# Norm floor from the transposed variance, the norm products in two parts, and other filler counts

### What does this kernel compute?

```python
h = _L0_tok_ref(x, L0_tok_w, L0_tok_b, 16)
h = jnp.concatenate([h, txt], axis=1)
h = h + attention(_layernorm(h))
# feed-forward, on hidden_states = _layernorm(h)
def _l2norm(x):
    n = jnp.sqrt(jnp.sum(x * x, axis=-1, keepdims=True))
    return x / jnp.maximum(n, 1e-12)
q = (hidden_states @ Wq.T + bq).reshape(b, s, H, QD)      # H = 8, QD = 64
mu = jnp.mean(q, axis=-1, keepdims=True)
var = jnp.mean((q - mu) ** 2, axis=-1, keepdims=True)
q = (q - mu) / jnp.sqrt(var + 1e-05) * ln_g + ln_b
q0, q1 = (q[..., :HALF], q[..., HALF:])
s0 = jnp.einsum('bshq,eq->bshe', _l2norm(q0), _l2norm(keys0))
s1 = jnp.einsum('bshq,eq->bshe', _l2norm(q1), _l2norm(keys1))
# top 16 of each list, top 16 of their sums, softmax, experts, sum
```

### What does the change do?

`norms_ps` becomes two steps. `normsA` makes the floor from one product, the transpose of the variance (plus eps) that ScalarE now also writes to the new `vars_`, in place of four products with the squares, and the first two of the four norm products. `normsB` makes the other two. In the loop, and for tile 9, `normsB` stands behind the head products `at_ps`; in the other places it stands behind the step named in the list. VectorE's floor and maximum wait for `normsB` where they waited for `norms_ps`. `sq` no longer waits for the norms of the tile before. Filler counts rise or fall in some twenty places outside the loop. The other hunks, left out, are of the same two kinds (the pair of norm steps placed, filler counts).

```diff
--- before.py
+++ after.py
...
@@ -154,6 +154,7 @@
         hn2s = sb("hn2s", [P, D])
         sqs = sb("sqs", [P, CH, P])
         sigmas = sb("sigmas", [ONE_ROW + 1, P])
+        vars_ = sb("vars_", [NH, P])
         vTs = sb("vTs", [P, CH, P])
         vsqs = sb("vsqs", [P, CH, P])
         floor_n = sb("floor_n", [P, NH])
...
@@ -422,13 +423,19 @@
                               kbd[:].rearrange("p a b -> p (a b)"), start=True, stop=True)
                 last.then_inc(S["scores_ps"], 1)
 
-            def norms_ps(t, *prior):
+            def normsA(t, *prior):
                 pe.wait_ge(S["vsq"], t + 1)
                 empty(pe, prior)
-                for c in range(CH):
-                    mm(small[:, 3, 2 * c:2 * c + 2], sqs[:, c, :], i8[:, 0, 0:2], start=True, stop=True)
+                mm(small[:, 3, 0:NH], vars_[:], ident[0:NH, 0:NH], start=True, stop=True)
+                for c in range(CH // 2):
                     last = mm(small[:, 3, 8 + 4 * c:12 + 4 * c], vsqs[:, c, :], i4[:], start=True, stop=True)
-                last.then_inc(S["norms_ps"], 1)
+                last.then_inc(S["normsA"], 1)
+
+            def normsB(t):
+                pe.wait_ge(S["vsq"], t + 1)
+                for c in range(CH // 2, CH):
+                    last = mm(small[:, 3, 8 + 4 * c:12 + 4 * c], vsqs[:, c, :], i4[:], start=True, stop=True)
+                last.then_inc(S["normsB"], 1)
 
             def inner_ps(t, *prior):
                 pe.wait_ge(S["hn2T"], t + 1)
...
@@ -508,6 +515,7 @@
             at_ps(0, "pos", 0)
             wg()
             ot_ps(0, "v", 0)
+            warm(3, wide[:, 0, :], "at", 0)
             pe.wait_ge(S["ld_wo"], 16)
             attn_ps(0, "hnT", 0)
             warm(7, wide[:, 0, :], "at", 0)
...
@@ -540,8 +548,9 @@
             pe.wait_ge(S["ld_dn"], 16 * len(DOWN_LOADS))
             pe.wait_ge(S["gsc"], 1)
             inner_ps(0, "vsq", 0)
-            norms_ps(0, "hnT", 2)
+            normsA(0, "hnT", 2)
             qk_ps(2, "scores", 0)
+            normsB(0)
             hn2T_ps(1, "ngm", 0)
             v_ps(2, "ot", 1)
             conv1()
...
@@ -732,8 +757,9 @@
             kt1(7, "ktA3", 6)
             inner_ps(5, "vT", 10)
             for i in range(13, 23):
-                norms_ps(i - 3, "outc", i - 9)
+                normsA(i - 3, "outc", i - 9)
                 at_ps(i - 1, "pos", i - 1)
+                normsB(i - 3)
                 hist1(i - 7, "hs2", i - 8)
                 kt2(i - 6)
                 ot_ps(i - 1, "v", i - 1)
...
@@ -753,10 +779,11 @@
                 v_ps(i, "sq", i - 2)
                 kt1(i - 5, "ktA3", i - 6)
                 inner_ps(i - 7, "vT", i - 2)
-            norms_ps(20, "outc", 14)
+            normsA(20, "outc", 14)
             kt2(17)
+            normsB(20)
             at_ps(22, "pos", 22)
-            warm(7, hist[:, 0, :], "hs2", 15)
+            warm(11, hist[:, 0, :], "hs2", 15)
             ot_ps(22, "v", 22)
             scores_ps(20, "at", 22)
             attn_ps(22, "ngm", 20)
...
@@ -821,15 +854,16 @@
             inner_ps(18, "vT", 23)
             warm(18, mid[:], "sq", 23)
             hist2(20, "hs1", 19)
+            warm(5, mid[:], "sq", 23)
             out_ps(18, "ngm", 23)
             hist1(20, "hs2", 20)
             inner_ps(19, "gelu", 18)
-            warm(16, mid[:], "sq", 23)
+            warm(23, mid[:], "sq", 23)
             out_ps(19, "outc", 18)
             inner_ps(20, "gelu", 19)
             kt1(21, "ktA3", 20)
             inner_ps(21, "gelu", 20)
-            warm(4, mid[:], "sq", 23)
+            warm(6, mid[:], "sq", 23)
             kt2(21)
             kt3(21)
             warm(4, mid[:], "sq", 23)
...
@@ -846,11 +880,11 @@
             warm(3, mid[:], "sq", 23)
             kt2(23)
             kt3(23)
-            warm(5, mid[:], "sq", 23)
+            warm(8, mid[:], "sq", 23)
             hist2(22, "hs2", 21)
             hist1(22, "hs2", 22)
             out_ps(21, "outc", 20)
-            warm(17, mid[:], "sq", 23)
+            warm(20, mid[:], "sq", 23)
             hist1(23, "hs1", 22)
             hist2(23, "hs1", 23)
             inner_ps(23, "gelu", 22)
...
@@ -997,11 +1031,11 @@
 
             def sq(t):
                 act.wait_ge(S["qc_ps"], t + 1)
-                reuse(act, S["norms_ps"], t)
                 A(sqs[:].rearrange("p c i -> p (c i)"), mid[:], ACT.Square).then_inc(S["sq"], 1)
 
             def sigma(t):
                 act.wait_ge(S["var_ps"], t + 1)
+                A(vars_[:], small[0:NH, 3, :], ACT.Identity, bias=eps[0:NH, :])
                 A(sigmas[0:NH, :], small[0:NH, 3, :], ACT.Sqrt, bias=eps[0:NH, :]).then_inc(S["sigma"], 1)
 
             def vT(t):
...
@@ -1665,12 +1699,12 @@
                                        ALU.mult).then_inc(S["nm3"], 1)
 
             def flo(t):
-                dve.wait_ge(S["norms_ps"], t + 1)
-                V.tensor_scalar(floor_n[:], small[:, 3, 0:NH], TINY, TINY * EPS, ALU.mult, ALU.add).then_inc(S["flo"], 1)
+                dve.wait_ge(S["normsB"], t + 1)
+                V.tensor_scalar(floor_n[:], small[:, 3, 0:NH], TINY, None, ALU.mult).then_inc(S["flo"], 1)
 
             def ngm(t):
                 dve.wait_ge(S["flo"], t + 1)
-                dve.wait_ge(S["norms_ps"], t + 1)
+                dve.wait_ge(S["normsB"], t + 1)
                 reuse(dve, S["nstd"], t)
                 V.tensor_tensor(norm2[:], small[:, 3, NH:NH + LISTS].rearrange("p (h l) -> p h l", l=2),
                                 floor_n[:].rearrange("p (h o) -> p h o", o=1).broadcast_to([P, NH, 2]),
...
```

More of the change, by code:

```diff
@@ L61 @@
 hn hnT_ps hnT qk_ps v_ps neg pos exp qk v at_ps at ot_ps ot attn_ps ln2s ln2a std2 rs2 nm2 yn yg h2
-ln3s ln3a std3 rs3 nm3 hn2 hn2T_ps hn2T qc_ps sq var_ps sigma vTb_ps vT vsq scores_ps norms_ps flo ngm nstd nrec
+ln3s ln3a std3 rs3 nm3 hn2 hn2T_ps hn2T qc_ps sq var_ps sigma vTb_ps vT vsq scores_ps normsA normsB flo ngm nstd nrec
 scores topa0 topa1 resta0 resta1 topb0 topb1 idxa0 idxa1 idxb0 idxb1 idx_f shd shm cells es besta brest bestb blast
@@ L553, in _ @@
             warm(4, fifth[:], "bclT", 0)
-            norms_ps(1, "sigma", 1)
+            normsA(1, "sigma", 1)
             ot_ps(2, "sq", 1)
+            normsB(1)
             attn_ps(2, "ngm", 1)
@@ L580, in _ @@
             qk_ps(4, "at", 3)
-            norms_ps(2, "sigma", 2)
+            normsA(2, "sigma", 2)
             v_ps(4, "sq", 2)
+            normsB(2)
             scores_ps(2, "pos", 4)
@@ L600, in _ @@
             scores_ps(3, "at", 4)
-            norms_ps(3, "outc", 0)
+            normsA(3, "outc", 0)
+            warm(3, fifth[:], "ktA3", 1)
             hist2(1, "hs1", 0)
+            normsB(3)
             attn_ps(4, "ngm", 3)
@@ L611, in _ @@
             inner_ps(2, "gelu", 1)
+            warm(2, fifth[:], "ktA3", 1)
             hn2T_ps(4, "outc", 1)
@@ L622, in _ @@
             qk_ps(6, "scores", 4)
-            norms_ps(4, "hnT", 6)
+            normsA(4, "hnT", 6)
             kt1(2, "ktA3", 1)
+            normsB(4)
             v_ps(6, "ot", 5)
@@ L631, in _ @@
             attn_ps(6, "ngm", 4)
+            warm(2, fifth[:], "ktA3", 2)
             hist2(2, "hs1", 1)
@@ L642, in _ @@
             kt3(3)
+            warm(2, hist[:, 0, :], "hs1", 2)
             at_ps(7, "pos", 7)
@@ L648, in _ @@
             attn_ps(7, "sigma", 5)
+            warm(2, fifth[:], "ktA3", 3)
             hist2(3, "hs1", 2)
@@ L655, in _ @@
             v_ps(8, "ot", 7)
-            norms_ps(5, "hn2T", 6)
+            normsA(5, "hn2T", 6)
             vTa_ps(6, "vsq", 5)
+            normsB(5)
             out_ps(3, "ngm", 5)
@@ L662, in _ @@
             var_ps(6, "hn2T", 7)
+            warm(3, fifth[:], "ktA3", 3)
             ot_ps(8, "sq", 6)
@@ L670, in _ @@
             qk_ps(9, "scores", 6)
-            norms_ps(6, "hnT", 9)
+            normsA(6, "hnT", 9)
             warm(8, fifth[:], "ktA3", 3)
             v_ps(9, "sq", 7)
+            normsB(6)
             var_ps(7, "ngm", 6)
@@ L680, in _ @@
             kt1(4, "ktA3", 3)
-            warm(3, hist[:, 0, :], "hs1", 3)
+            warm(9, hist[:, 0, :], "hs1", 3)
             kt2(4)
@@ L687, in _ @@
             kt3(4)
-            norms_ps(7, "hn2T", 8)
+            normsA(7, "hn2T", 8)
             vTa_ps(8, "vsq", 7)
+            normsB(7)
+            warm(3, hist[:, 0, :], "hs1", 3)
             qc_ps(8, "v", 10)
@@ L701, in _ @@
             hn2T_ps(9, "yn", 10)
-            norms_ps(8, "hn2T", 9)
+            normsA(8, "hn2T", 9)
             vTa_ps(9, "vsq", 8)
+            normsB(8)
             hnT_ps(11, "ngm", 8)
@@ L712, in _ @@
             inner_ps(4, "vsq", 9)
-            norms_ps(9, "sigma", 9)
+            normsA(9, "sigma", 9)
             at_ps(11, "pos", 11)
+            normsB(9)
             hist1(5, "hs1", 4)
@@ L778, in _ @@
             at_ps(23, "neg", 23)
-            norms_ps(21, "sigma", 21)
+            normsA(21, "sigma", 21)
```

(16 more changed lines are left out.)

### What did one profiled run look like?

How to read it: one execution, slowest core, us unless ns; L and a number is a source line. 1 busy time by engine, 2 the same in 40 slices (tenths; PEclk the granted TensorE clock), 3 DMA queues, 4 the chain that set the end, 5 groups by cost and what they waited for, 6 DMA issues and landing times.

```text
span 736.7 us, 19887 instructions
## 1 busy us (share of the span) xinstructions
PE 646.4 (88%) x5653; PEld 500.3 (68%) x5653; DVE 654.6 (89%) x5536; ACT 512.9 (70%) x958; POOL 338.4 (46%) x470
## 2 busy tenths in 40 slices
PE   4798999878888989899999999999999897988776
PEld 3577677657766767677777777777777675765554
DVE  1547899999999999999999999999999999899961
ACT  4776775878776577778778778678678675456531
POOL 2113543545545335653653653653643635235644
PEclk9998999999999879989889889889889898699987
DMA  7300000000000000000000000000000000000000
GB/s 183 124 1 1 2 2 6 5 1 5 6 3 1 3 1 1 5 7 2 4 6 4 3 6 4 4 5 6 1 5 6 2 5 1 5 6 5 1 6 12
DMA packets 9928, 8.44 MB, mean 11 GB/s; under 512 B 2389, under 2 KB 8762, under 8 KB 9690
## 3 DMA queue, kind: packets, MB, share of 16 engines
q1 hardware_dynamic: 9818, 7.16, 3.5%
HBM read 5.63 MB, written 1.52 MB: 10 GB/s over the span
## 4 chain that ended last, share of the span: by engine, by line
DVE 43%; PE 22%; issue 12%; ACT 12%; POOL 6%; POOLq 0%; ACTq 0%; DVEq 0%
DVE idx L1701 7%; DVE rest L1691 7%; DVE top L1686 5%; DVE ohlo L1804 5%; PE wide L421 4%; POOL qks L2228 4%; DVE idx L1706 4%; PE wide L361 3%; DVE top L1696 3%; PE hist L472 3%; PE mid L370 3%; DVE ctop L1762 3%; DVE crest L1768 2%; DVE wh L1807 2%; ACT L962 2%
## 5 line engine op out<-in xcount | busy, mean ns | idle before, releaser
L2228 POOL TENSOR_TENSOR qks<-exs,poss 128x1024 f32<-128x1024 f32 x24 | 57.9, 2414 | 146.5 <-DVE wh L1807 82.3
L1804 DVE TENSOR_SCALAR ohlo<-kt 128x256 bf16<-128x256 bf16 x768 | 106.5, 241 | 0.0
L1701 DVE FIND_INDEX8 idx<-top,scs 128x8 uint32<-128x64 f32 x384 | 76.0, 226 | 0.0
L1706 DVE FIND_INDEX8 idx<-top,rest 128x8 uint32<-128x64 f32 x384 | 75.8, 230 | 0.0
L1691 DVE MATCH_REPLACE8 rest<-top,scs 128x64 f32<-128x64 f32 x384 | 75.5, 215 | 0.2 <-issue 0.2
L2261 POOL TENSOR_TENSOR cell<-sv 128x64 f32<-128x64 f32 (+1 forms) x144 | 58.7, 443 | 26.6 <-issue 23.0
L472 PE MATMUL hist<-wh,ohlo 128*128 128x48 bf16 x1536 | 52.1, 191 | 11.2 <-ACT hs L1075 6.9
L472 PEld LDWEIGHTS hist<-wh,ohlo 128*128 128x128 bf16 x1536 | 48.5, 101 | 17.5 <-issue 10.3
L1075 ACT ACTIVATE hs<-hist 128x384 f32<-128x384 f32 x96 | 41.2, 481 | 25.1 <-PE hist L472 25.1
L1686 DVE MAX8 top<-scs 128x8 f32<-128x64 f32 x384 | 52.7, 213 | 4.0 <-ACT scs L1025 3.8
L344 PE MATMUL wide<-hnTs,wqk 128*128 128x128 f32 x384 | 51.9, 293 | 2.8 <-ACT hnTs L948 2.7
(11 more groups left out here) (196 smaller groups left out, 1934.3 us busy)
## 6 DMA issues: line engine op xcount, KB each, us to landing
hs<-in_xT_dram SPq DMA_DIRECT2D x1, 1536.0 KB
out_dram<-out_sb SPq DMA_DIRECT2D x93, 16.0 KB, 1.5
h_all<-in_txt_dram SPq DMA_DIRECT2D x4, 240.0 KB, 4.4
wqk<-in_wqkT_dram SPq DMA_DIRECT2D x1, 512.0 KB, 3.6
wtok<-in_tok_wT_dram SPq DMA_DIRECT2D x1, 384.0 KB
h_all<-in_txt_dram SPq DMA_DIRECT2D x4, 64.0 KB, 2.0
wv<-in_wvT_dram SPq DMA_DIRECT2D x1, 256.0 KB, 4.2
fwq<-in_ffn_wq_dram SPq DMA_DIRECT2D x1, 256.0 KB
```

The source lines that it names most:

```text
L1701: last = V.max_index(idx[:, n, 0:8], top[:, n, 0:8], scs[:, n, :])
L1706: last = V.max_index(idx[:, n, 8:16], top[:, n, 8:16], rest[:, n, :])
L1804: V.tensor_scalar(ohlo[:, :, i, :], lo, i - MIDDLE, None, ALU.is_equal)
L2228: G.tensor_tensor(qks[:].rearrange("p c i -> p (c i)"), exs[:], poss[:], ALU.add).then_inc(S["qk"], 1)
```

### What were the times without the change?

| | before |
|---|---|
| median of 3 runs | 739.69 us (739.37 to 740.26) |
| profiled execution | 738.51 us, span 736.7 us |
| PE busy | 646.4 us (88%) |
| DVE busy | 654.6 us (89%) |
| ACT busy | 512.9 us (70%) |
| POOL busy | 338.4 us (46%) |
| DVE busy, 100 to 700 us | 95.8 to 97.9 us of each 100 |
| PE busy, 400 to 500 us | 95.1 us, granted clock 0.86 |

### Faster or slower?

New time over old: 1.0338, so slower.

The changed kernel takes 764.15 us (median of 6 runs, 761.52 to 768.32), the kernel before, beside it, 739.53 us: a ratio of 1.0338 (95% interval 1.0307 to 1.0369), so it is slower by 3.4%. Its profiled execution took 761.52 us, with a span of 759.7 us (before 736.7 us).

A forecast was written before the change was run, and what follows sets the result against it. The prediction took VectorE to set the pace from 100 us on. It summed 739.7 + 17.5 (loop) + 1.5 (ahead of it) + 1 (end) to about 760 us, and predicted 759.5 us, range 750 to 767.

The forecast's parts named there:

- the stall that it named: In a steady round VectorE, working in order, stalls 2.6 us at the floor until normsB behind the head products is done.
- three terms: Added to 739.7 us: 17.5 us for ten loop rounds, 1.5 us ahead of the loop, 1 us at the end.
- the part ahead of the loop: Tiles 0 and 9 and others ahead of the loop, with normsB behind longer steps, may add 1 to 2 us.
- the end: After the loop, three more fillers at 0.32 us each, on 17 already outlasting the one-hots, add 1 us.
- the loop term: Steady rounds: the floor's stall, net of the old attention output wait, adds 1.75 us a round, 17.5 us over ten.
- the old wait for the attention output: VectorE's largest wait from 100 us on, 10.5 us over 12 waits, about 0.87 us a round; the stall swallows it.
- the 0.6 us a tile that TensorE saves: Fewer floor products save TensorE some 0.6 us a tile, ahead of the head products, where TensorE waits anyway.

### Why was the prediction right, and where its terms were off?

The prediction was 759.5 us, within 750 to 767, with 0.95 on slower; 764.15 us was measured, 3.4% above the kernel before. The direction, the place and the stall that it named are right, none of its three terms had the right size, and it named only one of two barriers. That the sum came within 5 us is in part luck: it added 20 us, the two traces differ by 23.0 us, and the part ahead of the loop, 10 us too small, was in part made up for by the loop, 4.3 us too large, and the end, 2.8 us too large.

**Main cause.** The second pair of norm products stands behind the head products, in the loop and for tile 9, and behind other steps for the other tiles. With the pair put back directly behind the first in all tiles, and all else of the change kept, the kernel took 736.32 us, a ratio to the kernel before of 0.9973 (0.9950 to 0.9995) where the changed kernel has 1.0338 (1.0307 to 1.0369). VectorE, which sets the pace, stands still at its floor step until that pair is done: 27.0 us in 14 waits from 100 us on, none before.

**The standstill at the floor.** The floor is VectorE's step on the norms, and it waits for the pair. The prediction said that VectorE, in order, would stand still at the floor until GpSimd's sum, the head products and the pair were through, and that a slower round would not loosen this, as the sum itself waits for VectorE's one-hots. That happened: from the floor of tile 11 to that of tile 20 the trace has 19.2 us of this wait, between 1.16 and 2.91 us in each round but the last. The Trainium skill, "PSUM — Partial Sum Buffer", section "Engine vs sequencer instructions", says that the queues of ScalarE, VectorE and GpSimd are strictly first in, first out; this trace agrees, as ScalarE's copy of the output products, with its input ready, stood behind a conversion of indices that waited 3.31 us for VectorE.

**The size of the loop term.** Predicted was a wait of 2.6 us less the old wait for the attention output, 0.87 us, so 1.75 us a round and 17.5 us over ten. Measured is 13.2 us from the floor of tile 10 to that of tile 20: the floor's wait added 19.24 us, and the waits for the attention output fell from 7.89 to 1.85 us. The 2.6 us took the head products, with the mask products ahead of them, at the 3.0 us of one round of the kernel before, in which TensorE ran at the low clock. In the rounds of the changed kernel they take anything from 1.7 to 3.05 us, since the fall of the clock comes at other moments in each round; where they take 1.7 us, at the full clock, the floor waits 1.16 or 1.17 us. So the wait wanders, where the prediction had it fixed. The pair itself was put at 0.45 us and took 0.61 us at the full clock and 1.01 us at the low one, which pulls the other way. The tenth wait of the loop, 1.68 us for tile 10, falls ahead of this stretch.

**The part ahead of the loop.** Predicted were 1 to 2 us, measured are 11.6 us up to the floor of tile 10: this is the term that was most under-sized. The same mechanism works there: the floor's waits up to tile 9 add up to 12.4 us (1.24, 5.08, 1.50, 0.39, 0.99 and 3.22 us) against 2.96 us in the kernel before, and with the 1.68 us of tile 10 that is 11.1 us more; all of VectorE's waits in this stretch grew by 11.5 us. With the pair put back behind the first in all tiles the trace reaches the floor of tile 10 at 299.11 us, against 311.63 us in the changed kernel and 300.02 us before. The prediction had seen that those pairs stand behind longer steps, and gave no working for them tile by tile as it did for the loop.

**The end.** Predicted was +1 us for three more fillers at 0.32 us each. The end became 1.8 us shorter; those twenty fillers took 4.48 us, less than the seventeen before (5.38 us), and ended 0.88 us ahead of the one-hots. The changed kernel with all the old filler counts took 767.23 us, a ratio of 1.0389 (1.0338 to 1.0439), so the new counts are no part of the loss. Whether they gain is not settled: with the pair back in its place the new counts gave 0.9973 and the old ones 0.9934, with intervals that overlap.

**What the prediction left out: a second barrier.** It had the floor's wait swallow the old wait for the attention output, as though the latter would otherwise stay 0.87 us plus the 0.45 us of the pair. With the floor moved in VectorE's list to stand right before the maximum that uses it, behind the index searches, the floor no longer waits in the loop, and the kernel still took 758.34 us (ratio 1.0255). Its trace, of the slowest of four executions, has rounds of 28.70 us, against 28.59 us in that of the fastest of six of the changed kernel: VectorE then waits 25.9 us for the attention output. TensorE's time ahead of the head products, which the four dropped products and the moved pair no longer fill, had become idle time, 1.40 us a round where 0.63 us stood in a round before. In that trace the granted clock falls to 0.5, the lower of its two levels (1.2 of 2.4 GHz), as the head products begin, and stays there for 7 to 10 us, across the head products, the pair (1.01 us in place of 0.61 us), the histogram and the output products (1.98 us in place of 1.09 us). Over ten rounds it is low for 82 us there, against 64 us in the kernel before and, as many, in the changed kernel: the low clock was there already, and the change alone didn't lengthen it. Four fillers in the gap keep the clock whole: with them and the late floor the kernel took 734.02 us (ratio 0.9933, 0.9901 to 0.9965), rounds 26.43 us; with them and the early floor, as the change has it, 752.72 us (ratio 1.0158). The two barriers hide one another: taking away the floor's wait alone gains 0.8%, the low clock alone 1.8%, both together 4.0%. The Trainium skill, "TensorE: Matmul & The Clock Gate", Part 1, puts it as "the default state is throttled, and activity releases the throttle"; these runs agree, as products that nobody reads shortened each round by 1.1 us (28.59 to 27.51 us) with the early floor, and by 2.3 us (28.70 to 26.43 us) with the late one.

**What the saved products are worth.** The prediction took the 0.6 us a tile that TensorE saves for worthless, since TensorE waits there anyway. The new variance product alone, with all norm products in one place and the old filler counts, took 733.32 us, a ratio of 0.9934 (0.9902 to 0.9965). So the change contained a gain of 0.7%, and the place of the pair turned it into a loss. Its trace is 4.6 us shorter: 4.2 us shorter in the loop, 5.1 us longer ahead of it and 5.4 us shorter behind it, so the gain can't be put down to the loop alone. In the loop five rounds took 26.2 to 26.5 us, with 1.1 to 3.1 us of low clock each, the other five 27.3 to 27.5 us with 4.6 to 7.0 us. Why the clock fell for less time in those rounds is not known.

**Left open.** The stalls ahead of the loop were taken away only together with those of the loop, though the trace shows the gain of each stretch. What decides how long the clock is low is open: with the product change alone TensorE's idle time ahead of the head products rose to 0.92 to 0.97 us a round, and the low clock fell from 64 to 43 us in ten rounds, so the length of that gap is not the rule. Fillers in the gap with the pair in its old place were not run, nor in the kernel before, so what they give without the change is not known. The share of ScalarE's queue in the late attention output of the changed kernel (2.08 us in one round) was not separated from the clock's.

### What carries over to other kernels?

Before a producer is moved behind a step that waits for another engine, add up the chain from that step's release to the producer's end, and set it against what the consumer's in-order list has to do in that time, for the odd tiles ahead of the loop as well as for the steady ones. When one wait is taken away and the time hardly moves, look for a second one of the same height with the first one gone: here 0.8% and 1.8% apart were 4.0% together. Look at TensorE's granted clock behind an idle gap as well as at the gap: filling one of 1.40 us with four useless products kept the clock up and was worth 1.1 to 2.3 us a round here. The length of the gap doesn't foretell the low clock, as the gaps of 0.92 to 0.97 us left by the product change alone went with less of it than the 0.45 to 0.84 us before.

### What did the runs show that was not expected?

The length of a round goes with a low stretch of TensorE's clock: in the kernel before the clock was at 0.5 for 6 to 7 us of each steady round of 27.3 us, and rounds without it, in the run with the filled gap and the late floor, took 26.4 us, in which VectorE waits for nothing. A whole clock is not enough by itself: with the filled gap and the early floor the rounds took 27.5 us. The mask and head products of a round took 3.05 us at the low level and 1.69 us at the full one. The idle time ahead of its fall was short, 0.63 us in a round of the kernel before and 1.40 us with the pair moved. In the run with the late floor the long and the short stretches came in turn, 10 and 7 us, and VectorE's wait for the attention output with them, 2.9 and 1.7 us.
